# Work on zeros before the first table, and two moves in the opening of a DLRM tower

**Profile.** One profiled execution on the slowest core, in us unless ns is written; L12 is line 12 of the kernel. 1 busy time (PEld: TensorE's weight loads), 2 busy tenths in 40 slices (PEclk: granted clock), 3 DMA queues, 4 the chain that ended last, 5 costly groups with the idle time before them and its releaser, 6 DMA issues.

```text
span 365.1 us, 13979 instructions
## 1 busy us (share of the span) xinstructions
PE 344.8 (94%) x6164; PEld 309.9 (85%) x6164; DVE 221.7 (61%) x452; ACT 197.8 (54%) x339; POOL 264.8 (73%) x276
## 2 busy tenths in 40 slices
PE   4979999988999999999999999999999999998986
PEld 3869888877879998899999999999989998896775
DVE  5896988744573676466673676566673676534142
ACT  4565935747563555463664555563664555555531
POOL 6777777777777777777777777777777777777330
PEclk9998999999999999999999999999999999999999
DMA  6999425432332423433333333333433323322110
GB/s 186 210 201 239 154 52 159 140 88 71 113 103 66 116 84 98 113 99 78 118 99 87 99 79 98 113 98 81 117 99 91 94 80 96 79 72 60 31 23 1
DMA packets 23104, 37.29 MB, mean 102 GB/s; under 512 B 6657, under 2 KB 14725, under 8 KB 23044
## 3 DMA queue, kind: packets, MB, share of 16 engines
q0 software_dynamic: 8576, 16.89, 17.4%
q1 hardware_dynamic: 11012, 11.64, 13.3%
q10 hardware_dynamic: 3456, 7.87, 7.1%
HBM read 33.27 MB, written 0.01 MB: 91 GB/s over the span
## 4 chain that ended last, share of the span: by engine, by line
PE 87%; DVE 7%; issue 2%; DMA 2%; ACT 1%; SPq 0%; DVEq 0%
PE bank_s L534 45%; PE bank_g L582 14%; PE bank_m L601 8%; PE bank_t L564 8%; PE bank_m L644 6%; DVE onehot L821 3%; PE bank_m L590 3%; PE bank_g L551 1%; DVE lo L802 1%; DMA vecs<-products 1%; PE bank_s L644 1%; PE bank_s L601 1%; PE bank_s L590 1%; DVE products L832 1%; DVE w_lo L854 1%
## 5 line engine op out<-in xcount | busy, mean ns | idle before, releaser
L503 POOL DMA_INDIRECT gathered<-in_tbl,ids_all x256 | 257.0, 1004 | 79.0 <-issue 77.7
L534 PE MATMUL bank_s<-onehot,hi 125*128 125x256 f32 x656 | 175.5, 304 | 4.6 <-DVE onehot L821 2.5
L821 DVE TENSOR_SCALAR onehot<-spread,row 125x768 fp32r<-125x768 int32 (+2 forms) x262 | 135.2, 551 | 53.6 <-PE bank_s L534 48.4
L534 PE MATMUL bank_s<-onehot,lo 125*128 125x256 f32 x656 | 164.0, 284 | 0.1
L534 PEld LDWEIGHTS bank_s<-onehot,hi 125*128 125x128 f32 x656 | 125.8, 192 | 13.1 <-DVE onehot L821 5.6
L534 PEld LDWEIGHTS bank_s<-onehot,lo 125*128 125x128 f32 x656 | 126.3, 193 | 0.3
L669 ACT ACTIVATE vecs<-bank_t 128x512 f32<-128x512 f32 x64 | 77.9, 1217 | 47.8 <-PE bank_t L564 46.9
L832 DVE COPY products<-bank_g 26x416 f32<-26x416 f32 x64 | 37.7, 589 | 47.4 <-PE bank_g L582 40.0
L582 PEld LDWEIGHTS bank_g<-vecs 128*26 128x26 f32 x4096 | 44.9, 103 | 19.5 <-issue 17.0
L582 PE MATMUL bank_g<-vecs 128*26 128x26 f32 x4096 | 55.6, 191 | 3.7 <-issue 2.9
L669 ACT ACTIVATE vecs<-bank_s 128x256 f32<-128x256 f32 (+1 forms) x112 | 48.6, 604 | 10.8 <-PE bank_s L534 10.4
(11 more groups left out here) (67 smaller groups left out, 199.2 us busy)
## 6 DMA issues: line engine op xcount, KB each, us to landing
spread<-in_ids_select ACTq DMA_DIRECT2D x18, 384.0 KB
gathered<-in_tbl,ids_all POOLq DMA_INDIRECT x256
products<-in_tbl SPq DMA_DIRECT2D x8, 448.0 KB
dense<-in_dense_t SPq DMA_DIRECT2D x8, 128.0 KB, 3.7
packed<-products SPq DMA_DIRECT2D x14, 64.0 KB
products<-in_w_pairs SPq DMA_DIRECT2D x1, 768.0 KB, 5.5
spread<-in_ids_select ACTq DMA_DIRECT2D x6, 128.0 KB
packed<-products SPq DMA_DIRECT2D x42, 4.5 KB
```

The costliest lines, as they stand in the source:

```text
L503: pool.indirect_dma_start(out=gathered[:, t % 2, SLOT_OF_GROUP[g] + j, :], out_offset=None, in_=tables[f - 1][:, :], in_offset=bass.Indire ...
L534: last = nc.tensor.matmul(dst[:, at:at + COLS], part[0:SEL_P, c * D:(c + 1) * D], onehot[0:SEL_P, slot, column + j * pitch:column + j * pi ...
L821: nc.vector.tensor_scalar(onehot[0:SEL_P, slot, column:column + n * pitch].rearrange("p (k b) -> p k b", k=n)[:, :, 0:COLS], ids_of(u, SEL_P),
```

**Old kernel.**

| what | us |
|---|---|
| median of 3 runs (lowest, highest) | 369.19 (369.07, 373.11) |
| profiled execution, its time | 366.91 |
| its span | 365.1 |
| TensorE matmuls busy | 344.8 (94%) |
| VectorE busy | 221.7 (61%) |
| ScalarE busy | 197.8 (54%) |
| GpSimd busy | 264.8 (73%) |

**Computes.**

```python
# 26 tables of (1000 to 125000) x 128 f32; batch 2048
e = jnp.stack([tbl_f[ids[:, f]] for f in range(26)], axis=1)      # rows picked by id
all_vecs = jnp.concatenate([dense[:, None, :], e], axis=1)        # 2048 x 27 x 128
inter = jnp.einsum('bnd,bmd->bnm', all_vecs, all_vecs)            # products of all pairs
z = jnp.concatenate([dense, inter[:, rows, cols]], axis=1)        # upper triangle, 351 pairs
h = jnp.concatenate([z, dense], axis=1)
h = jnp.maximum(h @ W_top1 + b_top1, 0.0)                         # 607 -> 512
h = jnp.maximum(h @ W_top2 + b_top2, 0.0)                         # 512 -> 256
y = h @ W_top3                                                    # 256 -> 1
```

**Modification.**

`work_on_zeros(n)` multiplies a zeroed block of `packed_lo` by itself n times into `bank_m`, whose result nobody reads: ten times before the ids of step 0, four before those of step 1, five before the first table is split. VectorE zeroes the block with one memset as its first instruction. The ids of the third and fourth step (`("ids", 2)`, `("ids", 3)`) move from before the first select to after the second and the fifth. The four groups of transposes of the first tile move from after selects 34, 38, 42, 46 to after 22, 26, 30, 36. The same steps move in ScalarE's stream, which walks the same list.

```diff
--- before.py
+++ after.py
@@ -204,17 +204,18 @@
         return out
 
     last = PAIRS - 1
-    out = [("ids", 0), ("ids", 1), ("lead", 0, HALF_CHUNKS), ("table_hi", 0, 0), ("table_lo", 0, 0),
-           ("lead", HALF_CHUNKS, THIRDS), ("table_hi", 0, 1), ("table_lo", 0, 1), ("ids", 2), ("ids", 3)]
+
+    out = [("zeros", 10), ("ids", 0), ("zeros", 4), ("ids", 1), ("lead", 0, HALF_CHUNKS), ("zeros", 5),
+           ("table_hi", 0, 0), ("table_lo", 0, 0), ("lead", HALF_CHUNKS, THIRDS), ("table_hi", 0, 1), ("table_lo", 0, 1)]
 
     early = {at: [("table_hi", k, 1)]
              for at, k in ((6, 1), (12, 2), (20, 3), (25, 4), (30, 5), (33, 6), (37, 7), (41, 8), (45, 9))}
     early.update({at: [("table_lo", k, 1)]
                   for at, k in ((7, 1), (13, 2), (22, 3), (27, 4), (31, 5), (35, 6), (39, 7), (43, 8), (47, 9))})
 
-    for at, u in ((18, 4), (23, 5), (34, 6), (36, 7), (44, 8), (60, 9)):
+    for at, u in ((2, 2), (5, 3), (18, 4), (23, 5), (34, 6), (36, 7), (44, 8), (60, 9)):
         early[at] = early.get(at, []) + [("ids", u)]
-    for at, step in ((34, clump(0, 0)), (38, clump(0, 1)), (42, clump(0, 2)), (46, clump(0, 3))):
+    for at, step in ((22, clump(0, 0)), (26, clump(0, 1)), (30, clump(0, 2)), (36, clump(0, 3))):
         early[at] = early.get(at, []) + step
     divided = [step for u in range(NDIVIDED) for step in chunks_of(*SELECTIONS[u])]
     out += weave(divided + chunks_of(0, 1) + chunks_of(1, 1) + chunks_of(0, 2) + chunks_of(0, 3), early) + [("w1",)]
@@ -351,6 +352,7 @@
         s_packed_hi, s_packed_lo = sem("s_packed_hi"), sem("s_packed_lo")
         s_mlp, s_m_act, s_m_dve, s_biased = sem("s_mlp"), sem("s_m_act"), sem("s_m_dve"), sem("s_biased")
         s_rows2 = sem("s_rows2")
+        s_zeros = sem("s_zeros")
         s_out = sem("s_out")
 
         block = ctx.enter_context(nc.Block())
@@ -537,6 +539,11 @@
                                                 stop=part is lo and c == chunks - 1, skip_group_check=True)
                 last.then_inc(s_sel, 1)
 
+            def work_on_zeros(n):
+                pe.wait_ge(s_zeros, 1)
+                for _ in range(n):
+                    nc.tensor.matmul(bank_m[:, 0:COLS], packed_lo[:, 0, 0:P], packed_lo[:, 0, :], start=True, stop=True)
+
             def spread_ids(u):
 
                 i, q = SELECTIONS[u]
@@ -646,7 +653,9 @@
                 last.then_inc(s_mlp, 1)
 
             for step in PLAN:
-                if step[0] == "ids":
+                if step[0] == "zeros":
+                    work_on_zeros(*step[1:])
+                elif step[0] == "ids":
                     spread_ids(*step[1:])
                 elif step[0] == "select":
                     select(*step[1:])
@@ -783,6 +792,7 @@
 
         @block.vector
         def _(dve):
+            nc.vector.memset(packed_lo[:, 0, :].bitcast(f32), 0.0).then_inc(s_zeros, 1)
             dve.wait_ge(s_iota, 2)
             nc.vector.tensor_copy(row8[:, :], row8_i[:, :])
             nc.vector.tensor_copy(row10[:, :], row10_i[:, :]).then_inc(s_rows, 1)
```

**Forecast.** TensorE, busy 94% of the span, was taken as the bound; the opening's terms summed to about 2.5 us, capped by the last gather at 1.7 us: 369.2 - 1.7 = 367.5 us, range 366.1 to 369.5 us.

**Effect.** The edit cost 0.53% of the run time.

| | before | after |
|---|---|---|
| median us (34 runs each, taken in turn) | 369.09 | 371.44 |
| lowest, highest us | 366.01, 373.38 | 367.53, 376.31 |
| ratio of after to before, 95% interval | | 1.0053 [1.0031, 1.0075] |
| profiled execution us, span us | 366.91, 365.1 | 371.61, 369.8 |

The change makes the kernel about 2 us slower. One execution differs from the next by several us in both kernels, so the 4.7 us between the two profiled spans are more than the change costs on average: the profiled execution of before is among its fastest.

A forecast was written before the change was run, and what follows sets the result against it.

The forecast's parts named there:

- the moved transposes pay more: Opening: three of four transpose groups, 0.44 us each, fall before select 30 into idle time; 1.3 us leaves after 27.2 us.
- second slow stretch: TensorE after the wait near 27 us: with gaps filled, 12 matmuls that took 2.56 us speed up, gaining 1.1 us.
- what the opening gives is carried along unchanged: TensorE from 60 to 334 us waits for almost nothing, so the opening's gain lasts until GpSimd's gathers at the end.
- The opening: Start of the kernel: its gains sum to about 2.5 us, of which busy VectorE may keep some.
- Fast first matmuls: Zeros before 7.7 us make the first selecting matmuls fast; alone little, as VectorE's one-hots may bring 0.5 us.
- Nor does the wait at 27.2 us go: TensorE's wait near 27.2 us stays, because ScalarE splits that table only once it has landed, at 23.3 us.
- VectorE then leaves little room: VectorE, busy over 90% from 35 to 45 us, may keep some of the opening's 2.5 us.
- This cap: End: last gather lands about 338.4 us, its transposes run at 340.15 us, so only about 1.7 us can pass.
- The rival: Opening: TensorE idles longer before 14.6 us, clock falls (2.2 us), group copies delay splits; ends at 370.5 us; no separate chance.

The follow-up runs named there:

- 128 narrow ones: The kernel before plus 128 matmuls of 4 x 4 in idle stretches before the first select; ratio 0.9961 [0.9905, 1.0016], median 371.56 us against 370.26 us.

**Why the prediction was wrong.**

It forecast 367.5 us, a gain of 1.7 us, and the kernel became about 2 us slower: 371.44 us against 369.09 us, ratio 1.0053 [1.0031, 1.0075].

**The main cause**, as far as the runs reach, is that 19 matmuls, 38 instructions with their weight loads, were put in front of everything that TensorE does. With 19 matmuls of 4 x 4 in their place, done in 0.64 us of idle time, and of the rest of the change only the memset that they read, the kernel took 1.0050 [1.0006, 1.0094] of the time before; with 19 such matmuls and the same memset behind TensorE's last useful matmul 0.9990 [0.9947, 1.0032]; with the moves of ids and transposes alone 0.9999 [0.9960, 1.0037]. With the wide zeros alone it took 1.0027 [0.9983, 1.0071], which goes the same way but is not clear of 1. This is the best supported account and no proof: the first two intervals overlap, and the first begins only 0.06% above 1. That the moves did not make the loss is on firmer ground, since their interval ends at 1.0037 and the whole change has 1.0053 [1.0031, 1.0075].

**Two steps failed.** The first is "the moved transposes pay more", with their 1.3 us and the 1.1 us of the second slow stretch: the moves alone gained at most 0.4%, about 1.5 us, and most likely nothing, and the second tile's first copy came at 55.87 us with them and at 56.14 us before. The points are gone through below.

The second is "what the opening gives is carried along unchanged". The prediction took TensorE's stretch from 60 to 334 us as fixed, since it waits there for no other engine. But the profile before did list idle time of TensorE with the releaser "issue", 17.0 us ahead of the weight loads and 2.9 us ahead of the matmuls of the product bursts, and I passed over it. 64 product matmuls and their weight loads start within 0.55 us when nothing holds them, about 4 ns for an instruction, where select matmuls take 119 ns each. These pauses are not a fixed amount: kernels with nothing added in front had 10.7, 12.7 and 13.8 us of them in one execution each, kernels with 38 instructions in front 12.6, 13.7 and 15.1 us. Some change their place with the count in front: a pause of 0.8 us near 72 us, and one of 0.3 to 1.3 us in the last tile, are in all three kernels with 38 instructions in front and in none of the five others, while pauses near 75 and 78 us become shorter or vanish. Others do not move. That the 2 us are such pauses fits this, and is not shown, as the sums overlap.

What the pauses wait for is not in any row. That it is the supply of instructions is a guess, for three reasons: the releaser is "issue", some places change with the number of instructions in front even when those do next to nothing, and the instruction queue moved 0.79 MB before in 48 packets of 16 KB (49 after), which is about 64 bytes for each of TensorE's 12328 matmuls and weight loads. One thing speaks against it: the queues of the trace after show no packet of the instruction queue at all from 71.5 to 73 us, where the pause near 72 us stands. The Trainium skill, "Runtime: NRT & Kernel Launch", section "Instruction fetch mechanics", says that an engine's instructions are refilled in blocks of 16 KiB, that is 256 instructions, and that this is mostly hidden. The size of the packets agrees with the trace; whether the refill is hidden in these bursts no run here shows. A shift by just 256 instructions did not restore the pattern of before: the pauses of 0.3 us near 75 us and of 1.5 us near 78 us were absent, and the whole change lengthened by 109 narrow matmuls to that shift took 1.0044 [1.0002, 1.0087]. Which rule picks the places stays open.

**The opening: forecast about 2.5 us gained, measured none.** The second tile's first copy starts at 56.14 us before and at 56.08 us after. One trace of each carries this only roughly: with the opening of before and the 19 narrow ones last it started at 55.27 us. Point by point:
- Fast first matmuls. The first four behind the zeros ran at 180 ns each; then, with 1.03 us of idle time just ahead of those four, the granted clock fell to its lower level (1.2 GHz; 0.50 of full from 10 to 15 us), and 14 took 3.30 us. 25 selecting matmuls ran slow after (0.41 us or more each in the timeline), 32 before. The Trainium skill, "TensorE: Matmul & The Clock Gate", Part 1, has just these two levels, 1.2 and 2.4 GHz, and says that the number of slow matmuls at the start differs between runs of a kernel. No kernel has two traces here, but with the same opening but for a memset, and the 19 narrow ones last, 24 were slow and not 32. So 25 against 32 need not be the work of the change; with the wide zeros alone 15 were slow.
- That this gains little was forecast and held, and more strongly than forecast: 15 slow matmuls or 32, the second tile began at 56.10 and 56.14 us.
- The second slow stretch did go: 12 matmuls took 1.64 us in place of 2.56 us. But it is not shown that the moved transposes did it. With the transposes in their old places the same 12 took 1.44 us with the wide zeros alone, with 19 narrow ones first and with 19 last, and 2.56 us with 128 narrow ones. This stretch comes and goes without the moves, and that it went here may be luck.
- "Nor does the wait at 27.2 us go" was right, and mis-sized: it moved back to 29.41 us. ScalarE, with the first two group copies now in front of it, started the sixth table's high part at 25.55 us, 2.2 us later than at 23.31 us; with the moves alone it was late too (25.36 us). The prediction had put this only into its rival. From that wait to the second tile's first copy it took 26.67 us and not 28.92 us, so the later start ate what was saved behind it.
- VectorE then leaves little room: after, it was busy for all of 40 to 45 us: behind the last table's low part it builds a one-hot that TensorE waits for, until 45.83 us after and 45.91 us before.

**The end.** The prediction let only 1.7 us pass, because of the last gather. This cap was never tested, since TensorE came to the last transposes at 344.22 us and not earlier than at 340.15 us.

**The rival.** The way to the other side that the prediction named led to 370.5 us, through a fallen clock and late splits. Both happened, and yet the second tile began as early as before, so the measured time lies near its figure by luck and not by its path.

**What to carry to other kernels.**

An engine that waits for no other one can still stand idle: where the profile says "issue" inside bursts of very short instructions, that stretch is not fixed. Here 19 nearly empty instructions in front, run in idle time, went with a kernel slower by half a per cent (interval 0.06% to 0.94%). Price a warm-up or a dummy instruction with this in the range, and test it with the same count of nearly empty instructions, in front and behind. Do not read a cost of 2 us off one pair of traces when executions of one kernel differ by 7 us: lay the trace of a changed kernel that is as fast as before beside them first, as the one with the moves alone is here. And before work is moved up into an engine's idle time, look at what the other engines on the same list must now do first: here ScalarE's group copies came with a table split that started 2.2 us later, and the opening gained nothing.

**What the runs showed of the hardware.**

- TensorE pauses in bursts of short matmuls, with no wait that the profile shows. In a few of 64 bursts the pauses go with the count of instructions in front (0.81, 0.79 and 0.76 us in one burst of three different kernels with 38 in front, none there in five others). In the bursts near 194 and 276 us one pause stands behind the 44th or 45th matmul whether 0, 38 or 256 instructions are in front.
- A clock at which the wide zeros and four matmuls behind them had run fast fell to 0.50 of full about 1.1 us after the first real matmul, with 1.03 us of idle time just ahead of that one.
- Single executions of one kernel differ by over 7 us on this one core: before took 366.79 to 374.39 us in one batch of 35, at a granted clock of 0.99 to 1.00. The pauses in the bursts, 10.7 to 13.8 us in three traces with nothing in front, may be a part of that.
